# Last FFN of a two-layer transformer: the scaling multiply moved from VectorE to GpSimd, and the x loads issued earlier

## The chip, the cores and the metric

One Trainium2 chip, eight cores. Each core runs the whole program on its own sequence of 2048 rows by 1024 columns; no core talks to another. The metric is the device time of the slowest core in microseconds.

## What is computed

Two layers, each attention and then an FFN, with a layer norm ahead of each. The change touches only the FFN of the second layer, which is the last stage of the program:

```python
def fp4_quant_dequant(x):                      # blocks of 16 along the last dimension
    scale = max(max(abs(xb)) / 6.0, 1e-12)
    q = nearest of [0, 0.5, 1, 1.5, 2, 3, 4, 6] to xb / scale, with its sign
    return q * scale
def fp4_linear(x, w):
    return fp4_quant_dequant(x) @ fp4_quant_dequant(w).T
x = x + fp4_linear(silu(fp4_linear(n, w_gate)) * fp4_linear(n, w_up), w_down)   # n = layernorm(x)
```

The widths are 1024 in, 2816 inside and 1024 out.

## The kernel before

The function `ffn1` is the last stage. It works through 16 tiles (`NT`) of 128 rows. The weights are already quantised and transposed in the core's memory. For each tile the 2816 inner columns are cut into six slices (`ISL`, k = 0 to 5): five of 512 columns and one of 256.

What must be quantised is called a piece: two pieces x(t,0) and x(t,1) of 512 columns for the normalised rows of a tile, and six pieces h(t,0) to h(t,5) for the inner slices. The list `pieces` fixes their order: within tile t it is h0, x0 of the next tile, h1, h2, x1 of the next tile, h3, h4, h5. So the eight pieces of a round are six of this tile and two of the next.

One piece passes through these operations, with buffers in rings (`src`, `yv`, `av`, `qv` have two each, `bm` four, `qb` eight):

- source (L1399 on VectorE for h: `pu` from the up matmul times `sg`, the silu that ScalarE made at L1504; L1512 on ScalarE for x)
- block maxima (L1410), scales (L1416), reciprocal scales (L1422), on VectorE
- `scaled` (L1429, VectorE): the source times the reciprocal of its block, both 32-bit in SBUF, output `f_y`
- magnitude (L1496, ScalarE), then `back_sum` (L1439, output `f_t`) and `back_round` (L1447, output `f_q`) on VectorE
- `out` (L1355, GpSimd): the rounded values times their scales, output `f_qb`
- transposes on TensorE (L1563, output `f_ptr`), copied by ScalarE (L1520 for x, L1529 for h)

Each engine has an order written out by hand and follows it strictly; the engines wait for each other by semaphores. VectorE's loop runs over n, the number of a piece. Step n does `scaled(n)`, `back_sum(n - 1)`, `front_scale(n + 1)`, `back_round(n - 1)`, `front_recip(n + 1)`, then, where their turn is, the row statistics `stats(t + 1)` (L1380 to L1384) and the addition `add(t - 1)` (L1388) of a finished tile, and last `front_source(n + 2)` and `front_max(n + 2)`. GpSimd's loop has `out(n)` and the two tiny operations of `rstd_mean`.

TensorE's loop runs over m, the number of an h slice: `gate_up(m)` (eight matmuls each at L1574 and L1580), the transposes of the slice four before it (`LT`), at k = 4 and 5 also the transposes of x0 and x1 of the next tile, and `down` of the slice five before it (L1595). A tile's first `gate_up` needs both x pieces. `down` of a tile's first slice waits for the `add` of the tile before it.

SyncE loads the rows of a tile into one of four buffers `xt` (L1325) and stores them (L1337) when `add` has finished. The load of tile t + 2 stands ahead of the store of tile t.

Of the kernel before, what the change touches and what calls it, by code (L numbers as in the profile page):

```python
# [12 lines left out]
ALU = mybir.AluOpType  # L13
# [5 lines left out]
NT = T // 128  # L19
# [1255 lines left out]
def ffn1(nc, cm, x_d, y_d, stg_d, weights):  # L1275
# [14 lines left out]
    src = [sb(f"src{i}", [128, 512], F32) for i in range(2)]  # L1290
    sg = [sb(f"sg{i}", [128, 512], F32) for i in range(2)]
    yv = [sb(f"y{i}", [128, 512], F32) for i in range(2)]
    av = [sb(f"a{i}", [128, 512], BF16) for i in range(2)]
    tv, qv = sb("t", [128, 512], F32), [sb(f"q{i}", [128, 512], BF16) for i in range(2)]
    bm = [sb(f"bm{i}", [128, 96], F32) for i in range(4)]
# [11 lines left out]
    sw, rd, scl, ys = sem("src_written"), sem("block_max"), sem("scale_and_recip"), sem("scaled")  # L1307
# [5 lines left out]
    pieces, at, group = ffn1_order()  # L1313

    def width(p):
        return 512 if p[0] == "x" else ISL[p[2]][1] - ISL[p[2]][0]

    def rows(t):
        r = (t - 2) % NT * 128
        return slice(r, r + 128)  # L1320

    def load(sp, t):
        if t >= 4:
            sp.wait_ge(st[t % 4], 16 * (t // 4))
        sp.dma_start(out=xt[t % 4][:], in_=x_d.ap()[rows(t), :]).then_inc(x_in[t % 4], 16)  # L1325

    def sync_f1(sp):
        load(sp, 2)
        load(sp, 3)
        for ic in range(first_down):  # L1330
            sp.dma_start(out=cm.wdT[0][:, ic * D:(ic + 1) * D], in_=stg_d.ap()[:, ic * 128:(ic + 1) * 128],
                         transpose=True).then_inc(wd_in[ic // 4], 16)
        for t in range(NT):
            if t >= 2 and t + 2 < NT:
                load(sp, t + 2)
            sp.wait_ge(ad, t + 1)
            sp.dma_start(out=y_d.ap()[rows(t), :], in_=xt[t % 4][:]).then_inc(st[t % 4], 16)  # L1337
        for i in range(4):
            sp.wait_ge(st[i], 16 * len(range(i, NT, 4)))

    def gpsimd_f1(g):
        def rstd_mean(t):
            c = (t % 2) * 16
            g.wait_ge(moments, 4 * t + 4)
            g.tensor_tensor(lst[:, c + 15:c + 16], lst[:, c + 14:c + 15], mh[:], ALU.pow).then_inc(rstd, 1)
            g.wait_ge(rstd, t + 1)
            g.tensor_scalar(lst[:, c + 14:c + 15], lst[:, c + 12:c + 13], lst[:, c + 15:c + 16], -1.0,
                            ALU.mult, ALU.mult).then_inc(nmr, 1)

        def out(n):  # L1350
            w = width(pieces[n])
            g.wait_ge(nq, n + 1)
            if n >= NQ:
                g.wait_ge(tr, group[pieces[n - NQ]] + 1)
            g.tensor_tensor(qb[n % NQ][:, 0:w].rearrange("p (b i) -> p b i", i=16),  # L1355
                            qv[n % 2][:, 0:w].rearrange("p (b i) -> p b i", i=16),
                            bm[n % 4][:, 32:32 + w // 16].unsqueeze(2).broadcast_to([128, w // 16, 16]),
                            ALU.mult).then_inc(qs, 1)

        g.memset(mh[:], -0.5).then_inc(mh_set, 1)  # L1360
        g.wait_ge(mh_set, 1)
        rstd_mean(0)
        out(0)
        out(1)
        rstd_mean(1)
        for n in range(2, len(pieces)):
            if n + 2 < len(pieces):
                what, t, k = pieces[n + 2]
                if what == "h" and k == 0 and t + 1 < NT:
                    rstd_mean(t + 1)  # L1370
            out(n)

    def vector_f1(v):
        def stats(t):
            c = (t % 2) * 16
            if t >= 2:
                v.wait_ge(x_in[t % 4], 16 * ((t + 2) // 4))
                v.wait_ge(xs, 2 * t - 2)
            for i in range(2):
                v.bn_stats(lst[:, c + 6 * i:c + 6 * i + 6], xt[t % 4][:, i * 512:(i + 1) * 512]).then_inc(moments, 1)  # L1380
            v.wait_ge(moments, 4 * t + 2)
            v.bn_aggr(lst[:, c + 12:c + 14], lst[:, c:c + 12]).then_inc(moments, 1)
            v.wait_ge(moments, 4 * t + 3)
            v.tensor_scalar_add(lst[:, c + 14:c + 15], lst[:, c + 13:c + 14], LNEPS).then_inc(moments, 1)  # L1384

        def add(t):
            v.wait_ge(dn, NK * (t + 1))
            v.tensor_add(xt[t % 4][:], pd[:], xt[t % 4][:]).then_inc(ad, 1)  # L1388

        def front_source(n):  # L1390
            what, t, k = pieces[n]
            w = width(pieces[n])
            if what == "h":
                m = NK * t + k
                if n >= 2:
                    v.wait_ge(ys, n - 1)
                v.wait_ge(um, m + 1)
                v.wait_ge(sil, m + 1)
                v.tensor_tensor(src[n % 2][:, 0:w], pu[m % 2][:, 0:w], sg[m % 2][:, 0:w], ALU.mult).then_inc(sw, 1)  # L1399

        def front_max(n):
            what, t, k = pieces[n]
            w = width(pieces[n])
            if what == "h":
                v.wait_ge(sw, NK * t + k + 1)
            else:
                v.wait_ge(xs, 2 * t + k + 1)
            if n >= 4:
                v.wait_ge(qs, n - 3)
            v.tensor_reduce(bm[n % 4][:, 0:w // 16].unsqueeze(2), src[n % 2][:, 0:w].rearrange("p (b i) -> p b i", i=16),  # L1410
                            AX.X, ALU.max, apply_absolute_value=True).then_inc(rd, 1)

        def front_scale(n):
            nb = width(pieces[n]) // 16
            v.wait_ge(rd, n + 1)
            v.tensor_scalar(bm[n % 4][:, 32:32 + nb], bm[n % 4][:, 0:nb], 1.0 / 6.0, 1e-12,  # L1416
                            ALU.mult, ALU.max).then_inc(scl, 1)

        def front_recip(n):
            nb = width(pieces[n]) // 16  # L1420
            v.wait_ge(scl, 2 * n + 1)
            v.reciprocal(bm[n % 4][:, 64:64 + nb], bm[n % 4][:, 32:32 + nb]).then_inc(scl, 1)  # L1422

        def scaled(n):
            w = width(pieces[n])
            v.wait_ge(scl, 2 * n + 2)
            if n >= 2:
                v.wait_ge(ts, n - 1)
            v.tensor_tensor(yv[n % 2][:, 0:w].rearrange("p (b i) -> p b i", i=16),  # L1429
                            src[n % 2][:, 0:w].rearrange("p (b i) -> p b i", i=16),  # L1430
                            bm[n % 4][:, 64:64 + w // 16].unsqueeze(2).broadcast_to([128, w // 16, 16]),
                            ALU.mult).then_inc(ys, 1)

        def back_sum(n):
            w = width(pieces[n])
            v.wait_ge(ab, n + 1)
            if n >= 1:
                v.wait_ge(nq, n)
            v.scalar_tensor_tensor(out=tv[:, 0:w], in0=av[n % 2][:, 0:w], scalar=1.5 * ROUND, in1=yv[n % 2][:, 0:w],  # L1439
                                   op0=ALU.max, op1=ALU.add).then_inc(ts, 1)  # L1440

        def back_round(n):
            w = width(pieces[n])
            v.wait_ge(ts, n + 1)
            if n >= 2:
                v.wait_ge(qs, n - 1)
            v.scalar_tensor_tensor(out=qv[n % 2][:, 0:w], in0=av[n % 2][:, 0:w], scalar=1.5 * ROUND, in1=tv[:, 0:w],  # L1447
                                   op0=ALU.max, op1=ALU.subtract).then_inc(nq, 1)

        N = len(pieces)  # L1450
        stats(0)
        front_max(0)
        front_max(1)
        for n in range(2):
            front_scale(n)
            front_recip(n)
        scaled(0)
        scaled(1)
        for n in range(2):
            back_sum(n)  # L1460
            back_round(n)
        stats(1)
        front_source(2)
        front_max(2)
        front_scale(2)
        front_recip(2)
        front_source(3)
        front_max(3)
        for n in range(2, N + 1):
            if n < N:  # L1470
                scaled(n)
            if n > 2:
                back_sum(n - 1)
            if n + 1 < N:
                front_scale(n + 1)
            if n > 2:
                back_round(n - 1)
            if n + 1 < N:
                front_recip(n + 1)
            if n + 2 < N:  # L1480
                what, t, k = pieces[n + 2]
                if what == "h" and k == 0 and t + 1 < NT:
                    stats(t + 1)
                if what == "h" and k == LT + 1 and t:
                    add(t - 1)
                front_source(n + 2)
                front_max(n + 2)
        add(NT - 1)
# [194 lines left out]
```

## Time and profile before

| | us |
|---|---|
| median of three runs | 2313.77 (2313.64 to 2314.73) |
| the profiled execution, slowest core (core 0) | 2316.4 |
| the other cores in that execution | 2294.1 to 2308.8 |
| the last FFN on core 0, from about | 1740 to 2316 |

Over the whole span of core 0 TensorE is busy 88% of the time, VectorE 81%, ScalarE 68% and GpSimd 22%. The profiled execution is one execution of its own, 2.6 us longer on its slowest core than the median of the timed runs; differences are worked out within it and then added to the median. Starts in the rows are microseconds from the start of the core's span. Where a duration is given for several instructions (x8), it runs from the start of the first to the end of the last. The ends of matmuls are modelled and overlap by a little.

### The profile page before, as it was taken

The numbers are of one execution on the slowest core, as the hardware profiler recorded it, in microseconds if no ns is written. First come the engines' busy times: TensorE is split into PE (matmuls) and PEld (weight loads), VectorE is DVE, ScalarE is ACT, GpSimd is POOL, SyncE is SP. The second block draws the span as 40 slices with busy tenths as digits, with TensorE's granted clock in tenths as the row PEclk, the third lists the DMA queues.
The fourth block names the chain that finished last, engine by engine and source line by source line (L and its number), as shares of the span: only waits on it lengthen the run. The fifth ranks groups of instructions, "written<-read, shape, count | busy, mean of one in ns | idle before, by whom it ended". The sixth has DMA issues, their size and how long they took to land. (4 is left out here: it accounts for less than half of the span.)

```text
span 2316.4 us, 43159 instructions; the slowest of 8 cores (2294.1 to 2316.4 us)
## 1 busy us (share of the span) xinstructions
PE 2043.9 (88%) x12872; PEld 810.8 (35%) x12960; DVE 1881.5 (81%) x2603; ACT 1583.6 (68%) x1980; POOL 499.0 (22%) x374
## 2 busy tenths in 40 slices
PE   4799999999998599989999999998775999999998
PEld 2333333333322244433333333322432444444444
DVE  5759999999999578758888999881766888888886
ACT  3569999999999356559999999996652433333333
POOL 0111011100001333302323232330321222222221
PEclk9999999999999799999999999998987999999999
DMA  8642022112104433114444543325664011011100
GB/s 190 183 60 42 5 45 45 37 10 46 36 13 44 91 92 92 65 54 104 104 115 104 140 117 94 110 72 117 210 203 78 10 37 37 19 37 37 37 20 28
DMA packets 118783, 172.59 MB, mean 75 GB/s; under 512 B 71552, under 2 KB 75648, under 8 KB 118416
## 3 DMA queue, kind: packets, MB, share of 16 engines
q1 hardware_dynamic: 79296, 146.75, 21.7%
q0 software_dynamic: 39264, 23.07, 7.5%
q8 instruction: 114, 1.87, 0.3%
q14 instruction: 109, 0.89, 0.1%
HBM read 135.07 MB, written 43.65 MB: 77 GB/s over the span
## 5 line engine op out<-in xcount | busy, mean ns | idle before, releaser
L618 DVE TENSOR_TENSOR a_msk<-a_psS,a_emask 128x1024 f32<-128x1024 f32 x512 | 589.0, 1217 | 45.5 <-PE a_psS L795 25.9
L719 ACT ACTIVATE a_ebf<-a_msk 128x1024 bf16<-128x1024 f32 x512 | 523.5, 1050 | 31.9 <-DVE a_msk L618 13.5
L724 ACT ACTIVATE a_ebf<-a_psS 128x1024 bf16<-128x1024 f32 x512 | 502.7, 1027 | 29.9 <-PE a_psS L795 13.2
L794 PE MATMUL a_psS<-a_qb,a_kb 64*128 64x512 bf16 x1024 | 394.0, 385 | 53.7 <-DVE a_msk L618 27.7
L805 PE MATMUL a_pA<-a_ebf,c_v_all 128*64 128x512 bf16 x1024 | 397.9, 389 | 17.1 <-ACT a_ebf L719 16.8
L806 PE MATMUL a_pA<-a_ebf,c_v_all 128*64 128x512 bf16 x1024 | 399.3, 390 | 0.0
L795 PE MATMUL a_psS<-a_qb,a_kb 64*128 64x512 bf16 x1024 | 397.4, 388 | 0.0
L811 PE MATMUL a_pB<-a_ebf,c_ones 128*64 128x512 bf16 x1024 | 391.2, 382 | 0.0
L810 PE MATMUL a_pB<-a_ebf,c_ones 128*64 128x512 bf16 x1024 | 390.0, 381 | 0.6 <-ACT a_lsum L708 0.2
L764 PE MATMUL a_pj<-c_u_fm,c_wqk 128*64 128x512 bf16 x960 | 334.1, 396 | 19.7 <-DVE a_kb L602 7.8
L766 PE MATMUL a_pj<-c_u_fm,c_wqk 128*64 128x512 bf16 x960 | 335.9, 398 | 0.0
L794 PEld LDWEIGHTS a_psS<-a_qb,a_kb 64*128 64x128 bf16 x1024 | 94.4, 92 | 479.7 <-issue 479.7
L296 POOL TENSOR_TENSOR p_wqb<-p_q,p_scale 128x1024 bf16<-128x1024 bf16 (+1 forms) x76 | 152.8, 2027 | 421.6 <-DVE p_q L287 421.5
L1496 ACT ACTIVATE f_a<-f_y 128x512 bf16<-128x512 f32 (+1 forms) x128 | 77.2, 604 | 209.0 <-DVE f_y L1429 208.8
L1355 POOL TENSOR_TENSOR f_qb<-f_q,f_bm 128x512 bf16<-128x512 bf16 (+1 forms) x128 | 129.0, 1008 | 387.5 <-DVE f_q L1447 352.7
L1595 PE MATMUL f_pd<-c_wd,f_hqT 128*128 128x512 bf16 x686 | 185.0, 415 | 4.7 <-DVE r_xt L1388 2.4
L1574 PE MATMUL f_pg<-f_wgT,f_xqT 128*128 128x512 bf16 x766 | 175.1, 372 | 2.1 <-ACT f_sg L1504 1.1
L438 POOL TENSOR_SCALAR c_attn<-a_mean,a_bv 128x512 bf16<-128x512 f32 x32 | 50.0, 1564 | 558.0 <-DVE a_mean L591 558.0
L1580 PE MATMUL f_pu<-f_wuT,f_xqT 128*128 128x512 bf16 (+1 forms) x739 | 164.8, 362 | 1.5
L764 PEld LDWEIGHTS a_pj<-c_u_fm,c_wqk 128*64 128x64 bf16 x960 | 91.9, 107 | 189.6 <-issue 177.0
L805 PEld LDWEIGHTS a_pA<-a_ebf,c_v_all 128*64 128x64 bf16 x1024 | 110.6, 108 | 124.4 <-issue 112.7
L810 PEld LDWEIGHTS a_pB<-a_ebf,c_ones 128*64 128x64 bf16 x1024 | 112.3, 110 | 69.7 <-issue 14.1
(165 smaller groups left out, 3398.3 us busy)
## 6 DMA issues: line engine op xcount, KB each, us to landing
a_emask<-a_gtab SPq DMA_DIRECT2D x16, 992.0 KB, 9.2
xs<-r_xt SPq DMA_DIRECT2D x30, 512.0 KB, 4.5
r_xt<-xs SPq DMA_DIRECT2D x30, 512.0 KB, 4.4
p_wch<-f_wd SPq DMA_DIRECT2D x32, 352.0 KB, 4.0
p_wch<-f_wg SPq DMA_DIRECT2D x22, 512.0 KB, 5.1
p_wch<-f_wu SPq DMA_DIRECT2D x22, 512.0 KB, 4.7
r_xt<-x SPq DMA_DIRECT2D x16, 512.0 KB, 5.2
y<-r_xt SPq DMA_DIRECT2D x16, 512.0 KB, 2.9
```

The lines of the kernel that those rows point to most:

```text
L618: v.tensor_tensor(m3, p3, e3, ALU.mult).then_inc(mk, 1)
L719: s.activation(out=ebf[g % NE][:], in_=msk[g % NM][:], func=AF.Exp).then_inc(ex, 1)
L724: s.activation(out=ebf[g % NE][:], in_=psS[g % 2][:], func=AF.Exp, scale=np.float32(0.125)).then_inc(ex, 1)
L764: pe.matmul(pqk(i)[0:64, :], wqk[hp % 2][:, w0:w0 + 64], u, start=(c == 0), stop=(c == NC - 1), tile_position=(0, 0))
L766: inst = pe.matmul(pqk(i)[64:128, :], wqk[hp % 2][:, w0 + 64:w0 + 128], u, start=(c == 0), stop=(c == NC - 1), tile_position=(0, 64))
L794: pe.matmul(psS[g % 2][:, 0:512], k[0:64, ksl], q[0:64, qsl], start=True, stop=True, tile_position=(0, 0))
L795: pe.matmul(psS[g % 2][:, 512:1024], k[64:128, ksl], q[64:128, qsl], start=True, stop=True, tile_position=(64, 0)).then_inc(sc, 1)
L805: pe.matmul(pA[b % 2][0:64, :], v_all[:, vb:vb + 64], e[:, 0:512], start=first, stop=last, tile_position=(0, 0))
L806: pe.matmul(pA[b % 2][64:128, :], v_all[:, vb + 64:vb + 128], e[:, 512:1024], start=first, stop=last, tile_position=(0, 64))
L810: pe.matmul(pB[0:64, :], ones[:, 0:64], e[:, 0:512], start=first, stop=last, tile_position=(0, 0))
L811: pe.matmul(pB[64:128, :], ones[:, 0:64], e[:, 512:1024], start=first, stop=last, tile_position=(0, 64)).then_inc(pvd, 1)
L1595: inst = pe.matmul(pd[:, fs * 512:(fs + 1) * 512], hqT[m % 3][:, ic * 128 - i0:ic * 128 - i0 + 128], wd[:, w0 + fs * 512:w0 + (fs + 1) * 512],
```

## The change

In the last FFN, `scaled` goes from VectorE to GpSimd. GpSimd's loop becomes: `scaled(n + 1)`, then `out(n - 1)`, then `rstd_mean` where its turn is. It waits for the reciprocals (`scl`) that VectorE makes, and for `ts`, the sum of the piece two before it, since `yv` has two buffers. In SyncE's queue the load of tile t + 4 now follows the store of tile t, whose landing it waits for; before, it stood ahead of the store of tile t + 2.

```diff
         for t in range(NT):
-            if t >= 2 and t + 2 < NT:
-                load(sp, t + 2)
             sp.wait_ge(ad, t + 1)
             sp.dma_start(out=y_d.ap()[rows(t), :], in_=xt[t % 4][:]).then_inc(st[t % 4], 16)
+            if t + 4 < NT:
+                load(sp, t + 4)
...
+        def scaled(n):
+            w = width(pieces[n])
+            g.wait_ge(scl, 2 * n + 2)
+            if n >= 2:
+                g.wait_ge(ts, n - 1)
+            g.tensor_tensor(yv[n % 2][:, 0:w].rearrange("p (b i) -> p b i", i=16),
+                            src[n % 2][:, 0:w].rearrange("p (b i) -> p b i", i=16),
+                            bm[n % 4][:, 64:64 + w // 16].unsqueeze(2).broadcast_to([128, w // 16, 16]),
+                            ALU.mult).then_inc(ys, 1)
...
         rstd_mean(0)
+        scaled(0)
+        scaled(1)
         out(0)
         out(1)
         rstd_mean(1)
+        scaled(2)
         for n in range(2, len(pieces)):
+            if n + 1 < len(pieces):
+                scaled(n + 1)
+            if n > 2:
+                out(n - 1)
             if n + 2 < len(pieces):
                 what, t, k = pieces[n + 2]
                 if what == "h" and k == 0 and t + 1 < NT:
                     rstd_mean(t + 1)
-            out(n)
+        out(len(pieces) - 1)
...
-        def scaled(n):
-            w = width(pieces[n])
-            v.wait_ge(scl, 2 * n + 2)
-            if n >= 2:
-                v.wait_ge(ts, n - 1)
-            v.tensor_tensor(yv[n % 2][:, 0:w].rearrange("p (b i) -> p b i", i=16),
-                            src[n % 2][:, 0:w].rearrange("p (b i) -> p b i", i=16),
-                            bm[n % 4][:, 64:64 + w // 16].unsqueeze(2).broadcast_to([128, w // 16, 16]),
-                            ALU.mult).then_inc(ys, 1)
...
-        scaled(0)
-        scaled(1)
...
         for n in range(2, N + 1):
-            if n < N:
-                scaled(n)
             if n > 2:
                 back_sum(n - 1)
```

## Rows read from the trace of the kernel before

**Rows 1.** Steady tiles, core 0: PE, PEld, DVE, ACT, POOL busy, PEclk, DMA, GB/s.
```profile
1790.00:2290.00 500.00, 466.49 (x2444) 231.39 (x2487) 415.38 (x845) 192.01 (x347) 126.14 (x143) 0.95 0.08 28
```

**Rows 2.** Who waited for whom, 1790 to 2290: us in total, times, longest.
```profile
DVE f_src L1399 <- PE f_pu L1580: 33.0, 29, 4.7
PE f_ptr L1563 <- POOL f_qb L1355: 30.1, 14, 2.5
DVE f_lst L1380 <- DMA r_xt<-xs: 20.8, 12, 3.0
```

**Rows 3.** TensorE, timeline 2121 to 2129: start, duration, operation, idle before it.
```profile
2121.54 1.89 PE L1580 MATMUL f_pu<-f_wuT,f_xqT 128*128 128x512 bf16 x8
2128.78 0.38 PE L1563 MATMUL f_ptr<-c_eye,f_qb 128*128 128x128 bf16 x4 [2.08 <-POOL f_qb L1355]
```

**Rows 4.** VectorE and GpSimd ahead of that wait of TensorE.
```profile
2123.45 0.34 DVE L1422 RECIPROCAL f_bm<-f_bm 128x32 f32<-128x32 f32 x1
2123.71 0.63 DVE L1399 TENSOR_TENSOR f_src<-f_pu,f_sg 128x512 f32<-128x512 f32 x1
2124.51 0.69 DVE L1410 TENSOR_REDUCE f_bm<-f_src 128x32 f32<-128x512 f32 x1 [0.17 <-DVE f_src L1399]
2125.11 0.68 DVE L1429 TENSOR_TENSOR f_y<-f_src,f_bm 128x512 f32<-128x512 f32 x1
2125.71 0.69 DVE L1439 SCALAR_TENSOR_TENSOR f_t<-f_a,f_y 128x512 f32<-128x512 bf16 x1
2126.57 0.69 DVE L1447 SCALAR_TENSOR_TENSOR f_q<-f_a,f_t 128x512 bf16<-128x512 bf16 x1
2127.18 0.34 DVE L1422 RECIPROCAL f_bm<-f_bm 128x32 f32<-128x32 f32 x1
2127.47 1.06 POOL L1355 TENSOR_TENSOR f_qb<-f_q,f_bm 128x512 bf16<-128x512 bf16 x1 [2.67 <-DVE f_q L1447]
```

**Rows 5.** Busy time and granted clock just behind that wait, columns as Rows 1.
```profile
2129.20:2132.40 3.20, 3.11 (x8) 1.18 (x8) 2.46 (x6) 1.23 (x2) 0.60 (x1) 0.50 0.91 326
```

**Rows 6.** The chain of waits one tile earlier: the same `out`.
```profile
2093.36 1.07 POOL f_qb L1355
```

**Rows 7.** GpSimd's groups with shapes: busy, mean ns, idle before.
```profile
L1355 POOL TENSOR_TENSOR f_qb<-f_q,f_bm 128x512 bf16<-128x512 bf16 x112 | 119.1, 1063 | 359.0 <-DVE f_q L1447 324.2 <-PE f_ptr L1563 34.8
L438 POOL TENSOR_SCALAR c_attn<-a_mean,a_bv 128x512 bf16<-128x512 f32 x32 | 50.0, 1564 | 558.0 <-DVE a_mean L591 558.0
L895 POOL TENSOR_TENSOR r_xt<-r_xt,r_bob 128x1024 f32<-128x1024 f32 x16 | 37.7, 2359 | 6.2 <-DMA r_bob<-a_bo_row 5.4 <-DMA r_xt<-x 0.8
L1355 POOL TENSOR_TENSOR f_qb<-f_q,f_bm 128x256 bf16<-128x256 bf16 x16 | 9.9, 622 | 28.5 <-DVE f_q L1447 28.5
```

**Rows 8.** VectorE and GpSimd at the same time, three places.
```profile
2116.73 1.06 POOL L1355 TENSOR_TENSOR f_qb<-f_q,f_bm 128x512 bf16<-128x512 bf16 x1 [2.85 <-DVE f_q L1447]
2117.31 1.02 DVE L1429 TENSOR_TENSOR f_y<-f_src,f_bm 128x512 f32<-128x512 f32 x1
2305.78 1.24 POOL L1355 TENSOR_TENSOR f_qb<-f_q,f_bm 128x512 bf16<-128x512 bf16 x1 [1.95 <-DVE f_q L1447]
2306.28 1.02 DVE L1447 SCALAR_TENSOR_TENSOR f_q<-f_a,f_t 128x256 bf16<-128x256 bf16 x1 [0.17 <-DVE f_t L1439]
2123.74 1.06 POOL L1355 TENSOR_TENSOR f_qb<-f_q,f_bm 128x512 bf16<-128x512 bf16 x1 [2.68 <-PE f_ptr L1563]
```

**Rows 9.** First tile: a wait of TensorE and matmuls behind it.
```profile
1785.88 0.58 PE L1563 MATMUL f_ptr<-c_eye,f_qb 128*128 128x128 bf16 x4 [4.17 <-POOL f_qb L1355]
1789.68 2.66 PE L1574 MATMUL f_pg<-f_wgT,f_xqT 128*128 128x512 bf16 x8
1792.18 1.89 PE L1580 MATMUL f_pu<-f_wuT,f_xqT 128*128 128x512 bf16 x8
```

**Rows 10.** VectorE after a load: statistics, then the next tile's first source.
```profile
2099.17 1.29 DVE L1380 BATCH_NORM_STATS2 f_lst<-r_xt 128x6 f32<-128x512 f32 x2 [1.53 <-DMA r_xt<-xs]
2102.10 0.69 DVE L1399 TENSOR_TENSOR f_src<-f_pu,f_sg 128x512 f32<-128x512 f32 x1 [1.07 <-PE f_pu L1580]
```

## The prediction

> **What bounds the kernel now.** I read three views of the last FFN in this order: the busy time by stage, the waits, and the order of time around the longest repeated wait. In the 500 us of steady tiles VectorE is busy 415 and TensorE 466, at a mean granted clock of 0.95 [rows 1]. Neither is full, so the question is which wait ends last. In that stretch TensorE waits for GpSimd's `f_qb` 14 times, once a tile, 30.1 us in all [rows 2]; no other wait of TensorE comes near it. VectorE in turn waits for TensorE's up matmuls 33.0 us and for the x load 20.8 us [rows 2]: it has spare time inside a tile.
>
> The one wait is that of the transposes of x1, the second x piece of the next tile. They start at 2128.78, after 2.08 us in which TensorE stood idle from 2126.70 on [rows 3]. What is late is told by VectorE's order. Its step for the source of h5 begins with the sum and rounding of x1, and it can't begin before the step for h4 has read TensorE's up result for h4. That result is there at 2121.54 + 1.89 = 2123.43 [rows 3], and with the 0.18 us that a semaphore takes the source could start at 2123.61. It starts at 2123.71 [rows 4]. So although VectorE looks like the bound, TensorE's own result is the gate at this point, with 0.10 us between the two. After the gate come source, maximum, `f_y` (0.60 us from its start to the next start), `f_t`, `f_q`, and the `out` of x1 from 2127.47 to 2128.53 [rows 4]. Behind the wait the clock stands at 1.2 GHz (0.50) for some 3.2 us, in which eight matmul records take 3.11 us [rows 5]; over all the steady tiles it is 0.95, that is mostly 2.4 GHz [rows 1]. A tile with all this takes 34.1 us, from one `out` of x1 to the next [rows 4, 6].
>
> **The change part by part.** *VectorE loses `f_y`.* That is about 5.5 us a tile, seven and a half pieces at over 0.68 us. But only what lies behind the gate counts: 0.60 us on the path (2125.11 to 2125.71 [rows 4]), and up to 0.10 us because VectorE no longer arrives late at the gate. The rest turns into more waiting for up matmuls. Gain: 0.60 to 0.70 us a tile.
>
> *`out` of x1 gets two things ahead of it.* GpSimd's new order in that step is `scaled` of h4 first and then `out` of x1. `scaled` of h4 needs the reciprocal of h4, which VectorE finishes at 2127.52, 0.26 us after `f_q` of x1 at 2127.26 [rows 4]. So `out` waits 0.26 us more, then the whole `scaled`, then a gap between two GpSimd instructions, for which I put 0.06.
>
> *The price of `scaled` on GpSimd* isn't in the trace: 128x512, 32-bit in and out. The nearest row in width and operation is `out` with 16-bit data, 1.06 us; from 256 to 512 columns it grows by 0.44 us, so 0.18 us of it is fixed. The nearest row in type is the 32-bit addition of 1024 columns, 2.36 us; with the same fixed part half of it is 1.27 us. The slowest row of this width is 1.56 us, with a 32-bit input [rows 7]. I take 1.27, the row of the same type and operation, and keep 1.06 and 1.56.
>
> *VectorE and GpSimd get in each other's way.* Where `f_y` started within an `out`, it took 1.02 us, not 0.68 [rows 4, 8]. An `f_q` of only 256 columns that started 0.50 us after an `out` took as long, 1.02 us, and ended 0.28 us after it; and that `out` took 1.24, not 1.06 [rows 8]. The source and the maximum ran beside an `out` (2123.74 to 2124.80) at 0.63 and 0.69 us [rows 4, 8], unharmed. So `f_y`, `f_t` and `f_q`, with both inputs in SBUF, stop for an `out`, and the others don't. Before, `f_t` and `f_q` nearly always ran while GpSimd was idle. Now each step has `scaled` and `out` back to back, 2.3 us, against `f_t` and `f_q`, 1.3 us. Reciprocal of h3 done at about 2123.8 at the latest (2123.79 before [rows 4]), `scaled` of h3 runs 2124.0 to 2125.3 and `out` of h2 to 2126.4, or 2126.8 if `f_t` gets between them; `f_q` of x1 would be due at about 2126.0. It loses 0.4 to 0.8 us. I take 0.7. The bounds are 0, if VectorE gets so far ahead that GpSimd is done by then, and a whole `out`, 1.06. The Trainium skill ("SBUF — State Buffer", Who interferes with whom) has it as an exclusive lock between GpSimd and a VectorE instruction with two SBUF inputs: the later one stands still until the other has finished. By that the loss is 0.8 and the waiting 0.1 more than my sum; if the two only shared the memory it would be 0.4 and 0.3 less.
>
> *The clock.* TensorE is idle longer before each slow stretch. After the 4.17 us wait of the first tile, at 1785.88, eight matmuls still take 2.66 us at 1789.68 and 1.89 only at 1792.18 [rows 9]. So they are slow for some 5.3 us, where 3.1 is usual; 2.2 us more at half speed cost 1.1 us. For a wait of 3.7 us I take 0.25 a tile, between 0 and 1.1.
>
> *The load.* SyncE issues one load per tile as before, one tile earlier. Behind it in its queue stands only the wait for the next `add`, some 30 us off, so its wait for the store's landing holds up nothing. It removes VectorE's wait of 1.53 us ahead of the statistics, but behind these VectorE waited 1.07 us for TensorE anyway [rows 10]. Worth nothing; without that cover it would be worth up to the 20.8 us [rows 2].
>
> *GpSimd as a whole* goes from 126 us busy in 500 [rows 1] to some 270. Not a bound.
>
> *First and last tile.* The first has no `down` work, and VectorE sets its pace, 3.73 us for a step with an h source, as from reciprocal to reciprocal here [rows 4]. Without `f_y` it could be 3.13, but the four instructions that now exclude each other take 1.27 + 1.06 + 0.60 + 0.60 = 3.5 us, with blocked starts 3.8 to 4.1. Over six steps that is -3.6 to +2 us, then the longer `out`, 1.6, and up to 1 us at the very start. I take +2.5 (-2 to +4.5). The end, whose last tile has no x pieces, I put at nothing.
>
> **Sum for a steady tile:** -0.60 - 0.10 + 0.26 + 0.06 + 1.27 + 0.7 = +1.6 us of waiting, + 0.25 for the clock = +1.85. The low end is -0.70 + 0.32 + 1.06 = +0.68, the high end -0.60 + 0.32 + 1.56 + 1.06 + 1.1 = +3.4. Fourteen such waits [rows 2]: +25.9 us (9.5 to 48). With the first tile +28.4. The profiled execution would go from 2316.4 to about 2345; on the median of 2313.77 that is 2342.2.
>
> **Rivals.**
> 1. *The engines miss each other.* VectorE, relieved, is so early that GpSimd has finished h3 and h2 before `f_q` of x1. For it: VectorE's spare time [rows 2]. Against: maximum and source take 1.4 us, GpSimd's two 2.3, so in a row of steps without waiting they always meet. Then +0.7 to +0.9 a tile: +10 to +14 us, 2324 to 2328.
> 2. *The slow stretch takes it up.* The fall of the clock comes at a time of its own and not a fixed time after the wait. If TensorE's longer idle time runs into the slow stretch, less matmul work runs at half speed; each microsecond so covered gives back 0.5. With an added wait of 0.7 and a stretch that begins 1.4 us inside it nothing is lost: +0 us, 2310 to 2318. Against: in these rows the slow stretch lies almost wholly on matmul work [rows 5], and 1.6 us is too much for it.
> 3. *VectorE is the bound, and the change is faster.* If the 2.07 us waits vanished with their slow stretches, 30.1 us and 14 x 1.6 us would go: 2261. It is decided by whether `scaled` on GpSimd with its 0.32 us costs less than the 0.70 gained, that is below 0.4 us. The quickest row of its width is 1.06, and TensorE's result is the gate within 0.1 us. Half of it would already count as this case.
> 4. *The two engines saturate each other.* If a waiting VectorE instruction lets two GpSimd instructions pass, each step takes 0.2 us of semaphore, 2.4 of GpSimd, 1.3 of `f_t` and `f_q` and 0.3 of reciprocal, 4.2 us, the source of h4 itself is late, and a tile loses over 3 us: above +44, past 2358.
>
> **How the numbers follow.** Forecast (+18 to +44 us) 0.60; rival 1 with its neighbourhood (+5 to +18) 0.20; rival 2: 0.07; rival 3: 0.05; rival 4: 0.08. Likeliest 2342. From 2321 to 2358 the first two hold 0.8. Within 0.2% of before, 4.6 us, counts as no change, which is about what a measurement of this kernel can tell; that is rival 2. So faster 0.05, same 0.08, slower 0.87.
>
> **What would show it.** Right: TensorE's 14 waits for `f_qb` grow from 30 us to over 50; `f_q` and `f_t` become longer on average than 0.69; `scaled` takes 1.2 to 1.4 us on GpSimd; between the `f_q` of x1 and its `out` lies one `scaled`; the wait for the load is gone and the time isn't better for it; VectorE's waits for up matmuls grow. Wrong: if TensorE no longer waits there, if tiles stay at 34.1 us although that wait has grown, or if another wait of TensorE appears.

## The result, and the profile after

The changed kernel is slower: 1.0079 times the time before, 95% interval 1.0063 to 1.0095, that is +18.3 us (14.6 to 22) on some 2314; the medians of four executions each are 2332.7 and 2314.3 us. Forecast was +28, with a range from +7 to +44. The profiled execution has a span of 2330.2 us on its slowest core, now core 1, where before it was 2316.4 on core 0. Ratios come with their intervals and leave out executions that a whole die spent disturbed, as was the fourth of the kernel before; the medians hold them.

Who waited for whom in the changed kernel, 1790 to 2290 (us in total, times, longest), against [rows 2]:

```profile
POOL f_y L1355 <- DVE f_bm L1439: 254.1, 112, 7.8
DVE f_src L1416 <- PE f_pu L1583: 79.3, 29, 7.3
PE f_ptr L1566 <- POOL f_qb L1365: 51.0, 14, 4.0
```

The line numbers have moved, the operations have not. TensorE waits for `f_qb` as often as before, 14 times, but 51.0 us in place of 30.1. VectorE waits 79.3 us for up matmuls in place of 33.0, and its 20.8 us of waiting for the load are gone from the list. Busy time and granted clock of the same stretch, with the columns of [rows 1]:

```profile
1790.00:2290.00 500.00, 449.03 (x2398) 223.42 (x2397) 399.42 (x715) 186.01 (x338) 239.13 (x250) 0.95 0.08 28
```

VectorE, which has given away 84 us of `f_y` in this stretch, is busy for only 16 us less than before (399 for 415).

The groups of GpSimd and of VectorE's affected operations in the same stretch (busy us, mean ns, idle before), against [rows 7]:

```profile
L1365 POOL TENSOR_TENSOR f_qb<-f_q,f_bm 128x512 bf16<-128x512 bf16 x98 | 112.3, 1145 | 0.0
L1446 DVE SCALAR_TENSOR_TENSOR f_t<-f_a,f_y 128x512 f32<-128x512 bf16 x99 | 107.7, 1088 | 0.1
L1355 POOL TENSOR_TENSOR f_y<-f_src,f_bm 128x512 f32<-128x512 f32 x98 | 103.6, 1058 | 229.2 <-DVE f_bm L1439 229.2
L1454 DVE SCALAR_TENSOR_TENSOR f_q<-f_a,f_t 128x512 bf16<-128x512 bf16 x99 | 68.4, 690 | 7.4 <-issue 0.4
L1433 DVE TENSOR_SCALAR f_bm<-f_bm 128x32 f32<-128x32 f32 x99 | 40.9, 413 | 0.0
```

`scaled` on GpSimd takes 1.06 us, no more than `out`. `f_t` has become longer (1.09 us on average, 0.69 where nothing is beside it [rows 4]), and so has the scale operation (L1433), 0.41 us for 0.17; `f_q` has not. That is where VectorE's relief went: `f_t` takes some 48 us more in this stretch and the scales some 23. The rows below and those at the end show both operations held up while GpSimd works.

The timeline ahead of one such wait, with the operations of [rows 3, 4] (start, duration, idle before):

```profile
2127.27 1.89 PE L1583 MATMUL f_pu<-f_wuT,f_xqT 128*128 128x512 bf16 x8
2129.25 0.34 DVE L1439 RECIPROCAL f_bm<-f_bm 128x32 f32<-128x32 f32 x1
2129.51 0.63 DVE L1416 TENSOR_TENSOR f_src<-f_pu,f_sg 128x512 f32<-128x512 f32 x1
2129.80 1.06 POOL L1355 TENSOR_TENSOR f_y<-f_src,f_bm 128x512 f32<-128x512 f32 x1 [1.88 <-DVE f_bm L1439]
2130.31 0.69 DVE L1427 TENSOR_REDUCE f_bm<-f_src 128x32 f32<-128x512 f32 x1 [0.17 <-DVE f_src L1416]
2130.81 1.06 POOL L1365 TENSOR_TENSOR f_qb<-f_q,f_bm 128x512 bf16<-128x512 bf16 x1
2130.91 1.50 DVE L1446 SCALAR_TENSOR_TENSOR f_t<-f_a,f_y 128x512 f32<-128x512 bf16 x1
2132.59 0.69 DVE L1454 SCALAR_TENSOR_TENSOR f_q<-f_a,f_t 128x512 bf16<-128x512 bf16 x1
2133.20 0.35 DVE L1439 RECIPROCAL f_bm<-f_bm 128x32 f32<-128x32 f32 x1
2133.75 1.06 POOL L1355 TENSOR_TENSOR f_y<-f_src,f_bm 128x512 f32<-128x512 f32 x1 [1.88 <-DVE f_bm L1439]
2134.77 1.05 POOL L1365 TENSOR_TENSOR f_qb<-f_q,f_bm 128x512 bf16<-128x512 bf16 x1
2136.07 0.58 PE L1566 MATMUL f_ptr<-c_eye,f_qb 128*128 128x128 bf16 x4 [3.63 <-POOL f_qb L1365]
```

From the end of the up matmuls of h4 (2129.16) to the transposes of x1 it is 6.91 us; before it was 5.35 (2123.43 to 2128.78). The 1.56 us more are: the source 0.07 later behind the end of the up matmuls (0.35 for 0.28), -0.60 for the absent `f_y`, +0.82 by which `f_t` of x1 stands behind the `out` of h2 (its next instruction but one starts 1.68 us after it, not 0.86), +0.25 for the reciprocal of h4, and +1.02 for `scaled` of h4.

TensorE's waits for x1 at both ends of the steady tiles, and the last of the first tile (the second row), in the changed kernel:

```profile
1746.49 0.59 PE L1566 MATMUL f_ptr<-c_eye,f_qb 128*128 128x128 bf16 x4 [18.87 <-POOL f_qb L1365]
1782.98 0.58 PE L1566 MATMUL f_ptr<-c_eye,f_qb 128*128 128x128 bf16 x4 [7.33 <-POOL f_qb L1365]
1818.60 0.58 PE L1566 MATMUL f_ptr<-c_eye,f_qb 128*128 128x128 bf16 x4 [3.61 <-POOL f_qb L1365]
2278.87 0.58 PE L1566 MATMUL f_ptr<-c_eye,f_qb 128*128 128x128 bf16 x4 [3.88 <-POOL f_qb L1365]
```

and in the kernel before:

```profile
1752.19 0.58 PE L1563 MATMUL f_ptr<-c_eye,f_qb 128*128 128x128 bf16 x4 [19.44 <-POOL f_qb L1355]
1820.92 0.38 PE L1563 MATMUL f_ptr<-c_eye,f_qb 128*128 128x128 bf16 x4 [2.08 <-POOL f_qb L1355]
2265.47 0.42 PE L1563 MATMUL f_ptr<-c_eye,f_qb 128*128 128x128 bf16 x4 [2.07 <-POOL f_qb L1355]
```

Thirteen tiles take 460.27 us (35.40 each) after and 444.55 (34.20) before: +1.2 us a tile, although each wait is 1.5 us longer. From its first transposes to the end the stage takes 583.7 us (1746.49 to 2330.2) after and 564.2 (1752.19 to 2316.4) before, +19.5. The first tile gives 2.8 of it (1746.49 to 1782.98 against 1752.19 to 1785.88 [rows 9]), the thirteen steady ones 15.7, and the second tile and the end 1.0.

Why a longer wait costs less than its length is seen in the granted clock (PEclk, the third number from the right; PE's busy time comes first) in three waits in a row and just behind each:

```profile
2098.54:2102.07 3.53, 0.02 (x1) 0.01 (x1) 3.29 (x6) 0.60 (x1) 2.07 (x2) 1.00 0.18 71
2102.07:2105.48 3.41, 3.39 (x19) 1.71 (x20) 2.76 (x8) 1.12 (x2) 1.84 (x3) 1.00 0.49 180
2132.44:2136.07 3.63, 0.00 (x1) 0.03 (x1) 3.38 (x7) 0.60 (x1) 2.07 (x2) 0.79 0.16 67
2136.07:2141.40 5.33, 5.33 (x16) 2.15 (x17) 2.74 (x8) 1.12 (x2) 2.44 (x4) 0.50 0.44 153
2168.90:2172.56 3.66, 0.11 (x3) 0.00 (x1) 3.30 (x8) 0.60 (x1) 2.07 (x2) 0.94 0.15 63
2172.56:2175.90 3.34, 3.31 (x12) 1.49 (x13) 2.77 (x8) 1.12 (x2) 1.76 (x3) 0.56 0.42 147
```

Before, every one of these waits was followed by some 3.4 us at 1.2 GHz, nearly all of them spent on matmuls [rows 5]. Now the tiles go mostly in threes. The first of these waits has no slow stretch at all. In the second the clock falls while TensorE still stands idle (0.79 over 3.63 us, that is 1.5 us at 1.2 GHz), and 5.3 us of matmuls at 1.2 GHz follow. In the third 0.4 us of the slow stretch lie inside the wait and 2.9 behind it. Together that is 10.2 us at 1.2 GHz in three tiles, no less than before (3 x 3.4), and the mean clock of the steady tiles is 0.95 in both kernels. But some 2.0 of the 10.2 us fall on idle time and slow nothing down. Over the thirteen steady tiles of all eight cores, a tile has 3.5 us at 1.2 GHz, of which 2.8 are on matmuls; before it was 3.4, all but 0.04 on matmuls.

### The profile page after: what moved, and what is told of

Its sections match the earlier page's. It is cut to its first block and busy times, and to the rows that moved or that the text cites. A ratio compares the mean times of both kernels' runs of the same rounds, so it can differ in the third digit from the quotient of the medians.

```text
span 2330.2 us, 43247 instructions; the slowest of 8 cores (2311.8 to 2330.2 us)
## 1 busy us (share of the span) xinstructions
PE 2039.1 (88%) x12960; PEld 808.4 (35%) x12960; DVE 1870.3 (80%) x2475; ACT 1582.7 (68%) x1980; POOL 631.9 (27%) x502
## 5 line engine op out<-in xcount | busy, mean ns | idle before, releaser
L1355 POOL TENSOR_TENSOR f_y<-f_src,f_bm 128x512 f32<-128x512 f32 (+1 forms) x128 | 128.6, 1005 | 303.4 <-DVE f_bm L1439 299.0
L1577 PE MATMUL f_pg<-f_wgT,f_xqT 128*128 128x512 bf16 (+1 forms) x768 | 174.1, 371 | 0.8 <-ACT f_xqT L1523 0.8
L1365 POOL TENSOR_TENSOR f_qb<-f_q,f_bm 128x512 bf16<-128x512 bf16 (+1 forms) x128 | 138.9, 1086 | 2.7 <-DVE f_q L1454 2.7
```

## The experiments

Each was compared with the kernel before on its own chip. The wait is TensorE's for x1 in an ordinary steady tile of its profile.

| kernel | ratio to before (95%) | wait, us |
|---|---|---|
| changed kernel | 1.0079 (1.0063 to 1.0095) | 3.53 |
| scaled on GpSimd alone | 1.0075 (1.0048 to 1.0101) | 3.5 |
| load alone | 0.9988 (0.9970 to 1.0006) | 2.1 |
| `out` ahead of `scaled` | 0.9859 (0.9815 to 0.9903) | 1.52 |
| before, x1 delayed by 0.6 | 1.0009 (0.9986 to 1.0031) | 2.65 |
| changed, `out` of h2 short | 1.0032 (1.0000 to 1.0064) | 2.71 |
| changed, `scaled` of h4 short | 1.0019 (1.0008 to 1.0029) | 2.71 |
| `out` first, x1 delayed by 0.6 | 1.0015 (0.9987 to 1.0044) | 2.1 |
| before, early x1 | 0.9933 (0.9903 to 0.9964) | none; another |
| changed, early x1 | 0.9902 (0.9872 to 0.9932) | none; another |
| early x1, `out` first | 0.9820 (0.9803 to 0.9836) | none; another |
| the same, `add` first | 0.9747 (0.9730 to 0.9764) | none |

**Which half of the change.** The changed kernel with the old load order:

```diff
+            if t >= 2 and t + 2 < NT:
+                load(sp, t + 2)
             sp.wait_ge(ad, t + 1)
...
-            if t + 4 < NT:
-                load(sp, t + 4)
```

> The changed kernel with the old load order: scaled on GpSimd alone. Theory A (all of the cost is the longer way from TensorE's up result of h4 to the out of x1; the load is worth nothing): 2330 to 2334 us, as the changed kernel, TensorE's 14 waits for f_qb 50 to 52 us. Rival B (the earlier load costs or gives something, for instance through its place behind the store): this kernel differs from the changed one by more than 4 us, to 2316 to 2326 if the load was the culprit.

and the kernel before with only the load moved (the load edit of the change on its own):

> The kernel before with only the load moved. Theory A: within 0.1% of before, 2312 to 2316 us, although VectorE's 20.8 us of waiting for the load in the steady tiles is gone. Rival B: a difference of over 3 us either way.

Measured 1.0075 and 0.9988: theory A on both counts. Waits in the first, 1790 to 2290:

```profile
PE f_ptr L1566 <- POOL f_qb L1365: 51.2, 14, 3.9
DVE f_lst L1397 <- DMA r_xt<-xs: 25.3, 12, 2.9
```

VectorE waits 25.3 us for loads and the time is that of the changed kernel, which waits for none. The load moved by itself takes that wait away, and its interval still holds no change. All of the slowdown is that of `scaled`.

**The order on GpSimd.** The changed kernel with two calls exchanged:

```diff
-            if n + 1 < len(pieces):
-                scaled(n + 1)
             if n > 2:
                 out(n - 1)
+            if n + 1 < len(pieces):
+                scaled(n + 1)
```

> The changed kernel with the two GpSimd operations of a step exchanged: out(n - 1) and then scaled(n + 1). The 1.28 us that out of x1 waited behind the reciprocal and the scaled of h4 are gone; VectorE still gets blocked, by some 0.7 us. Theory A (the order costs 1.28 of the 1.56 us a tile): TensorE waits 2.1 to 2.4 us at x1 in place of 3.6, a tile takes 34.1 to 34.4, the whole 2312 to 2320 us. Rival C (it is the blocking of VectorE by GpSimd that costs, wherever scaled stands): the wait stays over 3.2 us and the time over 2327.

Measured 0.9859, 2284 us: far better than theory A had it. Its waits and the mean granted clock of its steady tiles (busy times, then PEclk, DMA share, GB/s):

```profile
PE f_ptr L1566 <- POOL f_qb L1365: 23.2, 14, 2.1
```

```profile
1790.00:2260.00 470.00, 444.26 (x2449) 225.83 (x2492) 379.26 (x734) 190.70 (x348) 246.47 (x258) 1.00 0.08 30
```

The wait went to 1.5 us and not to the 2.1 to 2.4 I expected: `f_t` of x1 runs nearly unhindered here (0.79 us in one tile, for 1.50). A wait shorter by 0.55 us than before would alone be worth 8 us. The other thing is the clock: 1.00 over all the steady tiles, where it was 0.95 [rows 1]. No slow stretch follows any of this core's waits in the steady tiles; of 104 on the eight cores two have one, both of over 2.0 us. With some 3.4 us of matmuls a tile back at full speed, that is 1.7 us a tile, or 24 us. Neither theory A nor rival C had this.

VectorE is ahead of TensorE in most tiles of this kernel. It stood idle until the up result of h4 was there:

```profile
2132.13 0.69 DVE L1416 TENSOR_TENSOR f_src<-f_pu,f_sg 128x512 f32<-128x512 f32 x1 [0.30 <-PE f_pu L1583]
```

**What a wait costs.** That led to two kernels with the same pure delay of x1. In the first it is put into the kernel before, in the second into the kernel with `out` first:

```diff
         def out(n):
...
+            if pieces[n][0] == "x" and pieces[n][2] == 1:
+                g.tensor_tensor(spare[:, 0:256] ..., qv[n % 2][:, 0:256] ..., bm[n % 4][:, 32:48] ..., ALU.mult)
             g.tensor_tensor(qb[n % NQ][:, 0:w]...
```

> The kernel before with one more GpSimd operation of 256 columns (0.62 us) ahead of the out of each x1, written to a tile that nobody reads: a pure delay of x1 with no change elsewhere. It asks what a longer wait of TensorE costs. TensorE's wait grows from 2.08 to 2.7 us. If each microsecond of wait costs a microsecond (theory D): +9 to +10 us, 2323 to 2325. If the slow stretch of the clock behind the wait takes part of it up, as the changed kernel's tiles hint (1.46 us more wait, 1.22 us a tile more time) (theory E): +3 to +7 us.

> The kernel with out ahead of scaled (2284 us, TensorE's wait 1.52 us, its clock at 2.4 GHz throughout) with the 0.6 us operation ahead of each out of x1, which cost the kernel before nearly nothing. The wait becomes 2.1 us, as in the kernel before. Theory E (most of what out first won is the slow stretch that no longer follows the shorter wait): the slow stretches come back with the wait, and the time rises by 2.2 to 2.4 us a tile, to 2308 to 2318 us. Theory D (waits cost their own length and the clock little): +0.6 us a tile, 2291 to 2295 us.

Measured: 1.0009 and 1.0015. The same 0.6 us costs the kernel before nothing that shows (-3 to +7 us; theory D's +9 to +10 lies outside), and costs the kernel with `out` first 0.0156 of the time before, some 36 us (24 to 48), the whole of its gain. Theory E has the second, 2318 us by its ratio; in the first its +3 to +7 lies within the interval, though the middle is +2. Waits and clock of the second, 1790 to 2250:

```profile
PE f_ptr L1572 <- POOL f_qb L1371: 28.9, 13, 2.5
```

```profile
1790.00:2250.00 460.00, 431.14 (x2290) 213.78 (x2289) 361.26 (x685) 177.85 (x324) 236.23 (x253) 0.95 0.08 30
```

With the wait back at 2.1 us the clock is back at 0.95 on this core, and 87 of the 104 steady tiles of the eight cores have a slow stretch again. In the first, with 2.65 us of wait, tiles are unlike: core 1 has 33.0 us in every third tile, one with no slow stretch, and 34.3 to 34.8 in the others, where the kernel before has 34.1. On the mean of its eight cores a tile has 2.8 us at 1.2 GHz, 2.5 of them on matmuls, for 3.4 before; that gives back 0.4 of the 0.6 us.

**The two terms of the wait.** The changed kernel, first with `w = 32` for the `out` of h2 pieces, then with `w = 32` for `scaled` of h4 pieces, from the second tile on; both leave out the other 480 columns:

```diff
         def out(n):
             w = width(pieces[n])
+            if pieces[n][0] == "h" and pieces[n][1] >= 1 and pieces[n][2] == 2:
+                w = 32
```

> The changed kernel with the out of every h2 piece from the second tile on cut to 32 of its 512 columns (the others are left out, so the result is not the reference's). That out is what stood in the way of f_t of x1 for 0.82 us. Theory A with the port as a part of the cost: f_t of x1 takes 0.68 to 0.75 us again in place of 1.50, TensorE's wait falls from 3.5 to 2.7 to 2.8 us, and with a wait as long as in the kernel before plus 0.62 us the time comes to 2312 to 2322 us. Rival G (f_t waits for something else, such as its magnitude): f_t keeps its 1.5 us or the wait its 3.5, and the time 2330.

> The changed kernel with scaled of every h4 piece from the second tile on cut to 32 of its 512 columns (the others are left out, so the result is not the reference's). Theory A: the full scaled ahead of out of x1 cost 1.02 us from start to start, the short one some 0.25; TensorE's wait falls from 3.53 to 2.7 to 2.8 us, f_t of x1 keeps its 1.5 us, and the time comes to 2312 to 2322 us as for the other waits of that length. Rival H (out of x1 waits for another thing, such as the ring of f_qb): the wait stays over 3.3 us and the time about 2330.

In the first, `f_t` of x1 beside the short `out` and the wait behind it:

```profile
2056.10 0.24 POOL L1367 TENSOR_TENSOR f_qb<-f_q,f_bm 128x32 bf16<-128x32 bf16 x1
2056.20 0.68 DVE L1448 SCALAR_TENSOR_TENSOR f_t<-f_a,f_y 128x512 f32<-128x512 bf16 x1
2060.53 0.38 PE L1568 MATMUL f_ptr<-c_eye,f_qb 128*128 128x128 bf16 x4 [2.70 <-POOL f_qb L1367]
```

In the second, the short `scaled` ahead of `out` of x1:

```profile
2129.97 0.24 POOL L1357 TENSOR_TENSOR f_y<-f_src,f_bm 128x32 f32<-128x32 f32 x1 [1.88 <-DVE f_bm L1441]
2130.17 1.05 POOL L1367 TENSOR_TENSOR f_qb<-f_q,f_bm 128x512 bf16<-128x512 bf16 x1
```

Each takes the wait from 3.53 to 2.71 us, 0.82 off: the blocked `f_t` is worth all of its 0.82, and `scaled` in front 1.02 from start to start, of which the short one keeps 0.20. The times, 1.0032 and 1.0019, are nearly those of before, as is that of the kernel before with a wait of 2.65 us.

**x1 earlier.** The place of the second x piece in the order of pieces:

```diff
-            if k in (0, 2) and t + 1 < NT:
-                pieces.append(("x", t + 1, k // 2))
+            if k in (0, 1) and t + 1 < NT:
+                pieces.append(("x", t + 1, k))
```

in the kernel before, in the changed kernel, and with `out` first:

> The kernel before (scaled on VectorE, old load order), with the piece x1 of the next tile placed behind h1 in the order of pieces, no longer behind h2. Its rounding then comes ahead of the source of h4 on VectorE, and TensorE should find x1 ready. Theory A (the wait at x1 hangs on the place of its out behind TensorE's up result of h4): the wait of 2.07 us and the slow stretch behind it vanish; a tile falls from 34.1 to 30.5 us of TensorE's own work, or to the 31 to 32 that VectorE then needs: 2265 to 2285 us. Rival F (VectorE's load is the bound): the wait moves to another transpose and the time stays over 2300.

> The changed kernel (scaled on GpSimd, ahead of out) with the same early x1. Theory A: the later out costs nothing any more, since x1 has a whole step to spare: 2258 to 2280 us, within 10 us of the same edit in the kernel before. Rival C (VectorE and GpSimd shut each other out everywhere, and the step takes 3.8 us and more): VectorE becomes the bound, TensorE waits for other pieces, 2290 us or more.

> Early x1, scaled on GpSimd, out ahead of scaled. Theory A: with x1 off the path the order on GpSimd makes no difference: within 6 us of the kernel with early x1 and scaled first, 2255 to 2280 us. Rival C: over 2285 us.

TensorE's longest repeated wait in each, 1790 to 2250:

```profile
PE f_pd L1595 <- DVE r_xt L1388: 31.5, 14, 3.3
```

```profile
PE f_pd L1598 <- DVE r_xt L1405: 25.1, 14, 2.1
```

```profile
PE f_pd L1598 <- DVE r_xt L1405: 17.7, 14, 1.6
```

The wait for x1 is gone from all three. Another has come up: the first `down` of a tile waits for the `add` of the tile before, which VectorE does after sum, rounding and reciprocal. It kept the first two from their forecasts (2297 for 2265 to 2285, 2289 for 2258 to 2280); in the first, rival F was half right, as the wait did move. The third came within its forecast, 2273. Here the change's idea pays: with x1 out of the way and `out` first, `scaled` on GpSimd is faster than on VectorE by 0.0113 or 26 us. With `scaled` first the difference is 0.0031 or 7 us, and the two intervals overlap, so it is not shown. Theory A for the third, that the order makes no difference, was wrong: it makes 19 us. The wait for `add` accounts for 14 of the 26 us (31.5 to 17.7). The clock goes with it; the steady tiles with `scaled` on VectorE and those of the third kernel:

```profile
1790.00:2250.00 460.00, 427.32 (x2350) 214.45 (x2349) 397.58 (x812) 179.34 (x333) 121.64 (x137) 0.98 0.09 31
1790.00:2250.00 460.00, 442.33 (x2470) 223.66 (x2469) 381.97 (x732) 186.51 (x346) 245.23 (x257) 1.00 0.08 31
```

**The wait for `add`.** The third kernel with `add` at the start of its step:

```diff
         for n in range(2, N + 1):
+            if n + 2 < N:
+                what, t, k = pieces[n + 2]
+                if what == "h" and k == LT + 1 and t:
+                    add(t - 1)
             if n > 2:
                 back_sum(n - 1)
...
-                if what == "h" and k == LT + 1 and t:
-                    add(t - 1)
```

> Early x1, out ahead of scaled, and the add of a finished tile moved to the start of its VectorE step, ahead of the sum and rounding of a piece. In the kernel without this last edit (2273 us) TensorE's one wait is for that add, 1.17 to 1.3 us a tile. Theory A: that wait goes and TensorE works without a pause, 30.4 us a tile: 2254 to 2262 us. Rival F (VectorE has no room left, the wait comes back at another place): 2265 to 2275 us.

Measured 0.9747, 2256 us, the fastest of all, 58 us below before. Busy times in its steady tiles (PE first; PEclk third from the right) and TensorE's remaining waits up to 2250:

```profile
1790.00:2220.00 430.00, 428.22 (x2407) 217.52 (x2406) 383.21 (x716) 182.07 (x338) 247.71 (x254) 1.00 0.09 33
```

```profile
PE f_ptr L1568 <- POOL f_qb L1365: 2.3, 2, 1.4
PE f_pd L1600 <- DVE r_xt L1405: 1.8, 5, 0.6
PE f_pd L1600 <- ACT f_hqT L1534: 1.4, 1, 1.4
```

TensorE is busy for 428 of 430 us at 2.4 GHz: it is the bound of this stage at last.

## Why the prediction was right, and where it missed

*The gate.* Right in what it was used for. VectorE was given 0.68 us less work for each piece and TensorE's waits grew. The kernels with early x1 show it from the other side: with x1 no longer behind the source of h4, the wait is gone even where VectorE does all its old work. That TensorE's up result comes last ahead of that source is only nearly so. In the tile shown VectorE goes from the reciprocal to the source without a pause and starts 0.35 us behind the end of the up matmuls, where 0.18 is enough with `out` first, so VectorE itself is last by 0.17 us; in the ordinary tiles it starts 0.25 us behind them, and 0.29 before. Only with `out` first does VectorE wait for the up result here.

*VectorE's relief.* The forecast had all of the 5.5 us a tile beyond the 0.60 to 0.70 turn into waiting for up matmuls. Most of it was eaten up by blocking: VectorE is busy 16 us less, not 84, in the 500 us. Of the 46 us more of waiting for up matmuls a good part is the wait for the load in another place: with the load moved and nothing else, VectorE's 20.8 us for the load go to nothing and its 33.0 us for up matmuls become 55.0.

*The terms of the wait.* The sum was +1.6 us, measured +1.56 in one tile and +1.46 from 2.07 to 3.53 in the ordinary ones. `scaled` was put at 1.27 + 0.06 and was 1.02 from start to start: its 32-bit type costs nothing over `out`, and the row of the same operation, which also multiplies by a value per block, was the right one to take, not the addition of 1024 columns. The blocking was put at 0.7 and was 0.82, but at another place: `f_t` stands behind the `out` of h2, and then `f_q` runs free. The gain of 0.10 for an earlier source did not come; the blocked steps use up VectorE's lead, and the source starts 0.07 later in the tile shown, and 0.04 earlier in the ordinary ones. Misses of both signs cancel, so that the sum came out closer than its terms is luck. The Trainium skill ("SBUF — State Buffer", Who interferes with whom) has a VectorE instruction with two SBUF inputs contend with a GpSimd instruction that reads SBUF, under an exclusive lock. The trace agrees: `f_t`, due for 0.68 us, started 0.10 us into the `out` and ended 0.54 us after its end, so that nearly all of its work came after the `out`.

*The clock* is the step that failed, and the reason why +28 was forecast and +18 measured. I added 0.25 us a tile. The tiles grew by 1.20 with 1.46 more wait, so the term is -0.26; over 14 tiles that is 7 of the 10 us between forecast and result, and the smaller wait, 1.46 for 1.6, is 2. I reckoned from [rows 9] that a longer wait brings more matmul work at 1.2 GHz. The runs show less of it: 2.8 us a tile for 3.4, which at half speed gives back 0.3 us, about the 0.26 measured. The slow time itself did not shrink (3.5 us a tile for 3.4); 0.75 us of it now lies on TensorE's idle time. That is the mechanism of rival 2, each microsecond so covered giving back 0.5, and it belonged into the sum as a term below zero; it was too small to make rival 2 win. For a delay of 0.6 us it is one part of why nothing shows, and the tiles without any slow stretch are the larger one. The first tile, from which I took the term, shows the same. Behind its last wait, which was 4.17 us before and 7.33 after, the kernel before and the changed one have:

```profile
1785.88:1791.30 5.42, 5.19 (x15) 2.15 (x17) 3.34 (x9) 1.12 (x2) 1.87 (x3) 0.51 0.01 5
1782.98:1786.50 3.52, 3.52 (x12) 1.53 (x13) 2.04 (x6) 1.12 (x2) 2.44 (x4) 0.52 0.01 2
```

Behind the longer wait the slow matmuls take 3.4 us and not 5.3. What sets which wait has a slow stretch with it was not separated here beyond this, over 104 tiles of each kernel: 2 of them with waits of mostly 1.5 us, every one before with 2.07, three in four with 2.65 and two in three with 3.53. Of the waits of 2.1 us in the delayed kernel with `out` first 87 had one, so the length of the wait alone doesn't decide it.

*The load.* Right: nothing that shows, on its own and by its absence.

*The first tile* was put at +2.5 and gave 2.8; the wait for x1 there grew from 4.17 to 7.33 us. How the 2.8 splits into the terms of the forecast is not shown.

*GpSimd as a whole* went to 239 us busy in 500 and is no bound, as said; the forecast had some 270.

*Rival 3*, faster because VectorE is relieved, was wrong for this order of work. It is right for another: with `out` first the whole kernel is 33 us faster than before, and with x1 early as well `scaled` on GpSimd is worth 26 us over `scaled` on VectorE, the clock's share included.

## What to carry to other kernels

Work taken off a busy engine is worth what lies behind the last gate, and the engine that gets it must not do it ahead of something that is waited for: here the order of two calls on GpSimd decided between +18 and -33 us. Ask of each regular wait of TensorE whether a slow stretch follows it: here cutting such a wait by 0.55 us won nearly four times its length, and lengthening it by 0.6 cost too little to measure. What a longer wait costs depends on whether the slow stretch lies on matmuls or on the wait itself, so look at the clock inside the wait too. When one wait is removed, look up the next in the same list before giving the gain a number.

## What the runs showed of the hardware

A short scale operation of VectorE (32 columns, one SBUF input, 0.17 us alone) was held up by GpSimd too. I had counted it among those that run beside it. In the kernel with `out` first:

```profile
2125.68 1.50 POOL L1355 TENSOR_TENSOR f_y<-f_src,f_bm 128x512 f32<-128x512 f32 x1
2126.19 1.03 DVE L1433 TENSOR_SCALAR f_bm<-f_bm 128x32 f32<-128x32 f32 x1
```

It took 1.03 us, to the end of GpSimd's operation, and in the changed kernel its mean went from 0.17 to 0.41. GpSimd's own operation, which had started while an `f_t` was running (to 2126.27), took 1.50 us in place of 1.06: the two hold each other up in both directions. The source with one input in PSUM, the maximum and the reciprocal kept their times. The Trainium skill ("VectorE: DVE Perf Modes", Mode 2×_2P) has `tensor_scalar` among the operations that can read one tensor through both ports; this fits it. The other surprise is what the clock makes of a wait: 0.6 us of delay cost nothing measurable in one kernel and 36 us in another, and a slow stretch of 3.4 or 6.8 us can begin while TensorE is still idle.
